# Haar levels and last synthesis sums of half 1's images moved to GpSimd, inverse deviations and LayerNorm rows to ScalarE

## The chip, the cores and the metric

The kernel runs on one NeuronCore of a Trainium2 chip. The metric is device time in microseconds (us) of one execution. Five engines work side by side: TensorE (PE), VectorE (DVE), ScalarE (ACT), GpSimd (POOL) and SyncE (SP), which here only issues transfers. Each runs its own list of instructions in order, and they meet at semaphores.

## The reference, cut

Eight images of 256x256 go through three stages. The input `x` keeps its shape.

```python
# 1. three levels of Haar analysis; each level splits into a (average), h, v, d
details = []
for _ in range(3):
    cur, h, v, d = _dwt2(cur); details.append((h, v, d))
aw  = sigmoid(cur.reshape(B, -1) @ Wa + ba)
rec = cur * aw
for (h, v, d), (Wd, bd) in zip(reversed(details), params):
    w = softmax(flat(h, v, d) @ Wd + bd)              # three weights of an image and level
    rec = _idwt2(rec, h * w[0], v * w[1], d * w[2])
# 2. a state-space mixer on rows of 256 channels
h = rec + mixer(layernorm(rec))       # softplus, cumulative sums, projections, biases bc + bd
# 3. a quantised feed-forward part
h = h + ffn(layernorm(h))             # scales come from a maximum over all of x
```

`layernorm` is `(x - mean) / sqrt(var + 1e-5)` along a row.

## The kernel before

The images are split into two halves of four images. A half lies on 128 partitions, each with R = 8 rows of C = 256 values. The halves are worked one behind the other on every engine, so that half 1's analysis overlaps half 0's synthesis.

- **Analysis.** VectorE does half 0's three Haar levels (`analyse_level`: `across` adds and subtracts columns, `down` rows). For half 1 it does the first level alone (`across_second`, `down_second`, in two pairs of steps that stand in the gaps of half 0's softmax). Levels 2 and 3 of half 1 are made by TensorE with `ident` and `minus_ident` (`haar_level`, 7 matmuls each) and copied out by ScalarE (`haar_level_out`).
- **Band weights.** TensorE transposes the bands (`bands_transposed`), ScalarE copies them out (`bands_out`), TensorE forms dot products (`finest_dots`, `coarse_dots`), VectorE picks and sums (`own_strips`), TensorE adds over partitions (`logits`), VectorE and ScalarE make the softmax (`shifted_logits`, `softmax_exp`, `band_weights`).
- **Synthesis.** `synthesise_level` on VectorE, levels 2, 1, 0. Each has two products for the low columns, two for the high columns (`syn[n]`), and two sums into the row pairs. ScalarE scales the V band (`scale_vertical`).
- **First LayerNorm.** VectorE takes `moments` (4 instructions per half) and the variance, GpSimd raises it to -0.5 (`inverse_std`), VectorE forms the shift `nmr` (`centre`). ScalarE normalises half 0's eight rows and half 1's rows 0 to 3 (`normalise`), VectorE half 1's rows 4 to 7 (`normalise_rows`). GpSimd adds the mixer's bias to `h` once the rows are read (`add_bias`, four instructions of two rows per half).
- **Mixer.** TensorE transposes the rows (for half 1 rows 4 to 7 first), projects, and forms the direct products; ScalarE computes softplus and decays, VectorE `step_size`, `state_input`, `log_decay`, `state`; `add_mix` adds into `h` with the moments of the second LayerNorm.
- **Feed-forward.** Weights are quantised (`weight_maxima`, `weight_scales`, `quantise_weights`, `clamp_weights`, `ffn_weights_out`) while the mixer runs; then follow the maximum, quantisation, the gate, up and down products and the residual.

What sets the order is the order in which each engine's program is written; an engine whose next instruction waits does nothing else. Input transfers are issued by SP and ScalarE in the first microseconds.

## Time and profile before

| | before |
|---|---|
| three runs, us | 154.51, 152.99, 154.53 (median 154.51) |
| the profiled execution, us | 153.44 |
| its span, first to last instruction, us | 151.7 |
| VectorE busy, us (share) | 130.2 (86%) |
| TensorE busy | 116.7 (77%) |
| ScalarE busy | 78.3 (52%) |
| GpSimd busy | 43.7 (29%) |
| granted TensorE clock, mean | 0.914 |

How to read it: the share of busy time is a mean over stages with different limits. The chain that ended last and the timelines of single engines tell which engine the others wait for at a place. Times in a timeline count from the span's start.

### The profile page before, as it was taken

The numbers are of one execution on the slowest core, as the hardware profiler recorded it, in microseconds if no ns is written. First come the engines' busy times: TensorE is split into PE (matmuls) and PEld (weight loads), VectorE is DVE, ScalarE is ACT, GpSimd is POOL, SyncE is SP. The second block draws the span as 40 slices with busy tenths as digits, with TensorE's granted clock in tenths as the row PEclk, the third lists the DMA queues.
The fourth block names the chain that finished last, engine by engine and source line by source line (L and its number), as shares of the span: only waits on it lengthen the run. The fifth ranks groups of instructions, "written<-read, shape, count | busy, mean of one in ns | idle before, by whom it ended". The sixth has DMA issues, their size and how long they took to land.

```text
span 151.7 us, 1953 instructions
## 1 busy us (share of the span) xinstructions
PE 116.7 (77%) x655; PEld 78.7 (52%) x660; DVE 130.2 (86%) x257; ACT 78.3 (52%) x143; POOL 43.7 (29%) x58
## 2 busy tenths in 40 slices
PE   0659839997779972999999903968999998799710
PEld 0649737896355451864888803334545433475400
DVE  0799599963599999999999999859989898999991
ACT  4004107103296642076398079977999990794000
POOL 6631000000400099950000404000766570005720
PEclk9999955999758999599999995599999999999996
DMA  4999700000000000000000000000000000001176
GB/s 110 385 367 402 327 4 6 0 0 0 0 0 0 0 6 0 0 0 0 0 0 4 0 0 2 0 0 0 2 4 0 0 0 0 0 4 69 73 230 181
DMA packets 3035, 8.26 MB, mean 54 GB/s; under 512 B 466, under 2 KB 722, under 8 KB 2898
## 3 DMA queue, kind: packets, MB, share of 16 engines
q1 hardware_dynamic: 2738, 7.62, 14.1%
q10 hardware_dynamic: 288, 0.52, 0.9%
q8 instruction: 5, 0.08, 0.2%
q14 instruction: 4, 0.03, 0.1%
HBM read 6.05 MB, written 2.10 MB: 54 GB/s over the span
## 4 chain that ended last, share of the span: by engine, by line
DVE 51%; PE 21%; ACT 11%; issue 10%; DMA 3%; POOL 2%; ACTq 0%; DVEq 0%; POOLq 0%
PE bank L471 6%; PE bank L414 4%; PE bank L444 4%; DVE middle L1223 4%; DVE state_mem L1230 3%; DVE stats L987 3%; DVE wabs L1027 3%; DVE amax L1196 3%; DVE raw L1255 3%; PE bank L419 3%; DMA early<-in_x 3%; ACT early L773 3%; DVE early L1005 3%; ACT raw L874 3%; ACT state_mem L867 2%
## 5 line engine op out<-in xcount | busy, mean ns | idle before, releaser
L389 POOL TENSOR_TENSOR rstd<-var,minus_half 128x8 f32<-128x8 f32 x4 | 6.8, 1702 | 61.7 <-DVE var L993 61.7
L614 PE MATMUL bank<-state_mem,wqT 128*128 128x512 bf16 x78 | 18.2, 379 | 0.8 <-DVE state_mem L1186 0.6
L401 POOL TENSOR_TENSOR early<-raw,state_mem 128x512 f32<-128x512 f32 x10 | 13.0, 1298 | 18.3 <-ACT raw L874 18.3
L773 ACT ACTIVATE early<-h,nmr,rstd 128x256 f32<-128x256 f32 x25 | 12.8, 587 | 6.7 <-DVE nmr L998 6.7
L558 PE MATMUL bank<-mixer_w,early 128*128 128x256 f32 x64 | 16.0, 407 | 0.0
L867 ACT ACTIVATE state_mem<-bank,gscale 128x512 f32<-128x512 f32 x22 | 15.1, 752 | 1.2 <-PE bank L614 1.0
L627 PE MATMUL bank<-wqT,middle 128*128 128x256 bf16 (+1 forms) x96 | 12.8, 274 | 2.4 <-DVE middle L1223 2.4
L419 PE MATMUL bank<-restart,ident 128*128 128x512 bf16 x47 | 13.6, 440 | 1.2 <-DVE var L993 0.9
L558 PEld LDWEIGHTS bank<-mixer_w,early 128*128 128x128 f32 x64 | 12.9, 207 | 3.0 <-issue 1.1
L1196 DVE TENSOR_REDUCE amax<-early 128x1 f32<-128x1024 f32 x11 | 13.3, 1212 | 0.4 <-POOL early L401 0.3
L614 PEld LDWEIGHTS bank<-state_mem,wqT 128*128 128x128 bf16 x80 | 7.4, 98 | 10.0 <-DVE early L1204 1.1
L627 PEld LDWEIGHTS bank<-wqT,middle 128*128 128x128 bf16 (+1 forms) x96 | 8.3, 97 | 7.2 <-DVE middle L1223 4.0
L383 POOL TENSOR_TENSOR h<-h,bias 128x512 f32<-128x512 f32 x8 | 11.5, 1469 | 0.3 <-DVE early L1005 0.3
L880 ACT ACTIVATE raw<-early,ainv 128x512 int16<-128x512 f32 x14 | 8.7, 709 | 4.8 <-DVE ainv L1219 4.8
L414 PE MATMUL bank<-ident,early 128*128 128x128 f32 x32 | 7.4, 368 | 4.9 <-DVE early L1005 3.9
L987 DVE BATCH_NORM_STATS2 stats<-h 128x6 f32<-128x512 f32 x16 | 10.7, 696 | 0.3
L726 ACT ACTIVATE early<-bank 128x512 f32<-128x512 f32 x8 | 4.4, 593 | 12.8 <-PE bank L414 12.8
L1204 DVE SCALAR_TENSOR_TENSOR early<-bank,gscale,state_mem 128x512 f32<-128x512 f32 x12 | 8.8, 743 | 0.9 <-ACT state_mem L867 0.9
L406 POOL TENSOR_TENSOR early<-state_mem,h 128x512 f32<-128x512 f32 x4 | 5.5, 1385 | 14.3 <-DVE state_mem L1230 14.3
L419 PEld LDWEIGHTS bank<-restart,ident 128*128 128x128 bf16 x50 | 5.4, 112 | 7.5 <-issue 3.3
L471 PE MATMUL bank<-wT,early 128*128 128x96 f32 x48 | 9.2, 352 | 0.0
L414 PEld LDWEIGHTS bank<-ident,early 128*128 128x128 f32 x32 | 5.2, 184 | 7.6 <-DVE early L1005 4.9
(148 smaller groups left out, 244.8 us busy)
## 6 DMA issues: line engine op xcount, KB each, us to landing
out<-early SPq DMA_DIRECT2D x7, 256.0 KB, 2.8
early<-in_x SPq DMA_DIRECT2D x1, 1024.0 KB, 9.0
wT<-in_dot_weights SPq DMA_DIRECT2D x1, 784.0 KB, 7.0
raw<-in_gate_rows SPq DMA_DIRECT2D x1, 768.0 KB, 10.6
raw<-in_up_rows SPq DMA_DIRECT2D x1, 768.0 KB, 11.9
raw<-in_down_rows SPq DMA_DIRECT2D x1, 768.0 KB, 13.2
early<-in_x ACTq DMA_DIRECT2D x2, 256.0 KB, 4.9
early<-in_x SPq DMA_DIRECT2D x2, 256.0 KB, 4.7
```

The source lines that it names most:

```text
L383: nc.gpsimd.tensor_tensor(rows, rows, bias[:, :].unsqueeze(1).to_broadcast([P, 2, C]), ALU.add).then_inc(biased, 1)
L401: nc.gpsimd.tensor_tensor(act[:, u, :], up_s[:, m % UPS, :], silu[:, u % SIL, :], ALU.mult).then_inc(pool_act_ready, 1)
L414: return nc.tensor.transpose(dst, src, eye)
L419: nc.tensor.matmul(into[:, :], ident16[:, :], restart[:, 0:PAIR // 2].bitcast(bf16), start=True, stop=True)
L471: nc.tensor.matmul(own(half, 0)[:, 0:3 * S], bandT[:, half, 4 * b + r, :], wT1[:, b, :, r::4], start=(b + r == 0), stop=(b == 2 and r == 3 ...
L558: nc.tensor.matmul(own(half, MIX[n])[:, i * C:(i + 1) * C], xnT[:, half, c, (2 * n + i) * P:(2 * n + i + 1) * P], wd_t[:, c, :], start=(i ...
L614: last = nc.tensor.matmul(dst[:, :], w, xqT[:, k, c, :], start=(c == 0), stop=(c == CH - 1))
L627: return nc.tensor.matmul(down_bank(n, i)[:, i * C:(i + 1) * C], act_q[rows, unit_of[t, k], q * P:(q + 1) * P], wdT[rows, t, :], start=sta ...
L773: nc.scalar.activation(xn[:, half, r, :], h[:, half, r, :], ACT.Identity, bias=nmr[:, norm, half, r:r + 1], scale=rstd[:, norm, half, r:r ...
L867: nc.scalar.activation(silu[:, u % SIL, :], bank[2 * (u % 3)][:, :], ACT.Silu, scale=gscale[:, 0, t:t + 1]).then_inc(silu_ready, 1)
L987: return seq.mark(nc.vector.bn_stats(stats[:, norm, half, 2 * n:2 * n + 2, :].rearrange("p r k -> p (r k)"), h[:, half, 2 * n:2 * n + 2, : ...
L1196: nc.vector.tensor_reduce(amax[:, m:m + 1], act[:, 2 * m:2 * m + 2, :].rearrange("p a t -> p (a t)"), AX.X, ALU.max, apply_absolute_value= ...
```

## The change

It moves work between engines in the first 75 us, and one small step later on.

- **GpSimd** gets `analyse_second`: of half 1 the high columns of level 1 (one subtraction 128x1024, then V and D, 128x512 each), and, from VectorE's band A, levels 2 and 3 (12 instructions of 128x256 to 128x32). It also gets `high_columns(half)`: for the finest level of synthesis the two 128x512 sums of the scaled V and D bands, for both halves. The bias rows are now added behind `high_columns(0)`; `high_columns(1)` stands behind half 0's `add_bias`. `add_bias` now waits row pair by row pair. The power for 1/std goes.
- **VectorE** keeps the low columns of half 1's level 1 (`across_second`, `low_second`), and the gate weights' maximum moves ahead of half 0's strips. The finest level's two products for the high columns, the variances, and half 1's rows 4 to 7 of the first LayerNorm go.
- **ScalarE** gets 1/std as Ln and Exp (`inverse_std`), all eight rows of half 1, and a scaling of the D band (`dband`). `coefficients` moves behind `xn_out(0)`.
- **TensorE** loses both Haar levels; eight of half 1's transposes move ahead of half 0's logits.

```diff
+            def analyse_second():
+                add = nc.gpsimd.tensor_tensor
+                pool.wait_ge(x_in[-1], 16)
+                src = xt[:, 1, :, :]
+                seq.link(add(lohi1[0][:, 1, :, :], src[:, :, 0::2], src[:, :, 1::2], ALU.subtract))
+                dst = band[0][:, 1, :, :].rearrange("p b (r c) -> p b r c", c=C // 2)
+                for op, b in ((ALU.add, V_), (ALU.subtract, D_)):
+                    add(dst[:, b, :, :], lohi1[0][:, 1, 0::2, :], lohi1[0][:, 1, 1::2, :], op).then_inc(high_bands, 1)
+                pool.wait_ge(low_bands, 1)
+                for n in (1, 2):
+                    lh = lohi1[n]
+                    src = band[n - 1][:, 1, A_, :].rearrange("p (r c) -> p r c", r=R >> n)
+                    dst = band[n][:, 1, :, :].rearrange("p b (r c) -> p b r c", c=C >> (n + 1))
+                    seq.mark(add(lh[:, 0, :, :], src[:, :, 0::2], src[:, :, 1::2], ALU.add))
+                    seq.link(add(lh[:, 1, :, :], src[:, :, 0::2], src[:, :, 1::2], ALU.subtract))
+                    for op, lo in ((ALU.add, A_), (ALU.subtract, H_)):
+                        for k in range(2):
+                            add(dst[:, lo + k, :, :], lh[:, k, 0::2, :], lh[:, k, 1::2, :], op).then_inc(coarse_bands, 1)
...
+            def high_columns(half):
+                pool.wait_ge(v_ready, 4 * half + 4)
+                v, d = (w[:, half, :].rearrange("p (r c) -> p r c", c=C // 2) for w in (vband[0], dband))
+                for odd, op in enumerate((ALU.add, ALU.subtract)):
+                    nc.gpsimd.tensor_tensor(syn[0][:, 1, odd::2, :], v, d, op).then_inc(high_ready, 1)
...
-                pool.wait_ge(xn_ready, half * ACT_ROWS[0] + ACT_ROWS[half])
...
                 for n in range(R // 2):
+                    pool.wait_ge(xn_ready, half * R + 2 * n + 2)
...
-            inverse_std(0)
-            inverse_std(1)
             add_bias(0)
+            high_columns(1)
             add_bias(1)
-            inverse_std(2)
-            inverse_std(3)
...
+            def inverse_std(norm, half):
+                sc.wait_ge(stats_ready, norm * HALVES + half + 1)
+                seq.link(nc.scalar.activation(var[:, norm, half, :], stats[:, norm, half, :, 2], ACT.Ln, bias=eps[:, :],
+                                              scale=1.0 / C))
+                nc.scalar.activation(rstd[:, norm, half, :], var[:, norm, half, :], ACT.Exp, scale=-0.5).then_inc(rstd_ready, 1)
...
             softplus(0)
             decay_rate(0)
-            normalise(0, 1, range(ACT_ROWS[1]))
+            inverse_std(0, 1)
+            normalise(0, 1, range(R))
             decays(0)
...
+            inverse_std(1, 0)
             normalise(1, 0, range(R))
+            inverse_std(1, 1)
             ffn_weights_out(range(3))
...
-            second = across_second()
+            seq.wait(across_second())
+            low_second(ALU.add, A_)
+            low_second(ALU.subtract, H_)
+            weight_maxima(0)
             own_strips(0)
-            seq.wait(second)
-            down_second(ALU.subtract, H_)
             shifted_logits(0)
-            down_second(ALU.add, A_).then_inc(bands[1], 1)
             band_weights(0)
...
             centre(0, 1)
-            normalise_rows(0, 1, range(ACT_ROWS[1], R))
             state_input(0)
             log_decay(0)
-            weight_maxima(0)
+            weight_maxima(1)
             state(0)
-            weight_maxima(1)
```

VectorE's list from half 1's first step to half 0's softmax, before (`picked` and `part` are the strips, `zc` the logits, `ez` their exponentials, `middle` holds the bands):

```order
L922 TENSOR_TENSOR early<-early 128x1024
L923 TENSOR_TENSOR early<-early 128x1024
L936 CAST ident<-ident 128x128
L938 TENSOR_TENSOR picked<-bank,strip_mask 128x320
L940 TENSOR_REDUCE part<-picked 128x10
L929 TENSOR_TENSOR middle<-early 128x512 x2
L947 TENSOR_SCALAR zc<-bank 128x1
L948 TENSOR_REDUCE top<-bank 128x3
L949 TENSOR_TENSOR zc<-bank,top 128x9
L929 TENSOR_TENSOR middle<-early 128x512 x2
L956 TENSOR_SCALAR den<-ez 128x1
```

The same place of the changed kernel (`state_mem` holds the low columns, `wabs` takes the gate weights' maximum):

```order
L924 TENSOR_TENSOR state_mem<-early 128x1024
L929 TENSOR_TENSOR middle<-state_mem 128x512 x2
L1030 TENSOR_REDUCE wabs<-raw 128x6
L935 CAST ident<-ident 128x128
L937 TENSOR_TENSOR picked<-bank,strip_mask 128x320
L939 TENSOR_REDUCE part<-picked 128x10
L946 TENSOR_SCALAR zc<-bank 128x1
L947 TENSOR_REDUCE top<-bank 128x3
L948 TENSOR_TENSOR zc<-bank,top 128x9
L955 TENSOR_SCALAR den<-ez 128x1
```

One 128x1024 step and two 128x512 steps have gone, nothing stands between the strips, the logits and the softmax, and the maximum stands ahead of the strips.

GpSimd's list between its constants and the feed-forward part, before:

```order
L374 TENSOR_TENSOR bias<-bias_rows 128x256
L389 TENSOR_TENSOR rstd<-var,minus_half 128x8 x2
L383 TENSOR_TENSOR h<-h,bias 128x512 x8
L389 TENSOR_TENSOR rstd<-var,minus_half 128x8 x2
L401 TENSOR_TENSOR early<-raw,state_mem 128x512 x10
```

The same place of the changed kernel (L380 to L393 are half 1's analysis, L402 the high columns, L414 the bias additions):

```order
L380 TENSOR_TENSOR state_mem<-early 128x1024
L383 TENSOR_TENSOR middle<-state_mem 128x512 x2
L389 TENSOR_TENSOR state_mem<-middle 128x256
L390 TENSOR_TENSOR state_mem<-middle 128x256
L393 TENSOR_TENSOR middle<-state_mem 128x128 x4
L389 TENSOR_TENSOR state_mem<-middle 128x64
L390 TENSOR_TENSOR state_mem<-middle 128x64
L393 TENSOR_TENSOR middle<-state_mem 128x32 x4
L402 TENSOR_TENSOR early<-middle,state_mem 128x4x128 x2
L407 TENSOR_TENSOR bias<-bias_rows 128x256
L414 TENSOR_TENSOR h<-h,bias 128x512 x4
L402 TENSOR_TENSOR early<-middle,state_mem 128x4x128 x2
```

The four powers have gone, and half 1's high columns stand behind half 0's four bias additions.

## Rows read from the trace of the kernel before

**Rows 1.** The page, part 4: the chain by engine.
```profile
DVE 51%; PE 21%; ACT 11%; issue 10%; DMA 3%; POOL 2%; ACTq 0%; DVEq 0%; POOLq 0%
```

**Rows 2.** Timeline of VectorE, 12 to 29 us: start, us, engine, line, operation, [idle<-releaser].
```profile
12.97 0.75 DVE L895 TENSOR_TENSOR early<-middle 128x64 f32<-128x64 f32 x1
13.64 0.21 DVE L896 TENSOR_TENSOR early<-middle 128x64 f32<-128x64 f32 x1
...
14.42 1.23 DVE L922 TENSOR_TENSOR early<-early 128x1024 f32<-128x1024 f32 x1
...
18.43 0.49 DVE L938 TENSOR_TENSOR picked<-bank,strip_mask 128x320 f32<-128x320 f32 x1 [1.51 <-PE bank L482]
...
19.36 1.28 DVE L929 TENSOR_TENSOR middle<-early 128x512 f32<-128x512 f32 x2
...
27.86 0.75 DVE L977 SCALAR_TENSOR_TENSOR early<-middle,wts 128x512 f32<-128x512 f32 x1
```

**Rows 3.** Timeline of VectorE, 36 to 61 us.
```profile
36.54 0.49 DVE L938 TENSOR_TENSOR picked<-bank,strip_mask 128x320 f32<-128x320 f32 x1 [3.53 <-PE bank L482]
...
40.80 0.17 DVE L998 SCALAR_TENSOR_TENSOR nmr<-stats,rstd 128x8 f32<-128x8 f32 x1 [1.50 <-POOL rstd L389]
...
48.02 1.23 DVE L981 TENSOR_TENSOR h<-early 128x1024 f32<-128x1024 f32 x1
...
50.41 2.51 DVE L987 BATCH_NORM_STATS2 stats<-h 128x6 f32<-128x512 f32 x4
...
53.89 1.33 DVE L1056 TENSOR_TENSOR state_mem<-state_mem 128x512 f32<-128x512 f32 x1
...
55.33 5.07 DVE L1005 TENSOR_SCALAR early<-h,rstd,nmr 128x256 f32<-128x256 f32 x4
```

**Rows 4.** Timeline of GpSimd, and its bias line (ns min/median/max).
```profile
12.90 0.73 POOL L374 TENSOR_TENSOR bias<-bias_rows 128x256 f32<-128x256 f32 x1 [3.75 <-DMA bias_rows<-in_row_params]
...
54.81 5.43 POOL L383 TENSOR_TENSOR h<-h,bias 128x512 f32<-128x512 f32 x4
60.54 6.07 POOL L383 TENSOR_TENSOR h<-h,bias 128x512 f32<-128x512 f32 x4 [0.30 <-DVE early L1005]
...
L383 POOL TENSOR_TENSOR h<-h,bias x8: 1272/1313/2190, 54.8 to 65.3; 128x512 f32<-128x512 f32 x8
```

**Rows 5.** Timeline of VectorE, 64 to 96 us.
```profile
64.16 1.74 DVE L1027 TENSOR_REDUCE wabs<-raw 128x6 f32<-128x1536 f32 x1
65.82 1.33 DVE L1078 TENSOR_TENSOR state_mem<-state_mem 128x512 f32<-128x512 f32 x1
...
73.31 1.27 DVE L1056 TENSOR_TENSOR state_mem<-state_mem 128x512 f32<-128x512 f32 x1
...
78.31 0.68 DVE L1078 TENSOR_TENSOR state_mem<-state_mem 128x512 f32<-128x512 f32 x1
...
94.48 1.06 DVE L1005 TENSOR_SCALAR early<-h,rstd,nmr 128x256 f32<-128x256 f32 x3
```

**Rows 6.** Timeline of ScalarE, 23 to 72 us.
```profile
23.03 1.23 ACT L744 ACTIVATE middle<-middle,wts 128x32 f32<-128x32 f32 x3 [1.74 <-DVE wts L960]
...
35.42 0.19 ACT L721 ACTIVATE acol<-acol 128x1 f32<-128x1 f32 x1
...
43.11 3.04 ACT L773 ACTIVATE early<-h,nmr,rstd 128x256 f32<-128x256 f32 x6
...
55.25 0.72 ACT L800 ACTIVATE state_mem<-state_mem,acol 128x512 f32<-128x512 f32 x1 [2.60 <-DVE state_mem L1056]
...
71.24 0.63 ACT L793 ACTIVATE state_mem<-state_mem 128x512 f32<-128x512 f32 x1
```

**Rows 7.** The chain in order of time: start, us, what.
```profile
92.05 1.82 ACT wqT L764 x2
```

**Rows 8.** The issue of half 1's input; DMA issues (last column: us to landing).
```profile
2.18 0.56 SPq L322 DMA_DIRECT2D early<-in_x  x1
...
early<-in_x SPq DMA_DIRECT2D x1, 1024.0 KB, 9.0
```

More of the change, by code:

```diff
@@ L139, in build_tower @@
         acol = sb("acol", [P, 5])
+        lohi1 = [state_mem.take([P, 2, R >> n, C >> (n + 1)]) for n in range(3)]
+        state_mem.clear()
         za = state_mem.take([P, HALVES, PAIR])
@@ L423, in spread @@
                 return transpose(dst, column.to_broadcast([P, P]), ident[:, :])
-            def haar_level(n):
-                rows, width = R >> n, C >> (n + 1)
-                pe.wait_ge(minus_ready, 1)
-                if n == 1:
-                    pe.wait_ge(bands[1], 1)
-                    pe.wait_ge(bT_ready[0], 4)
-                else:
-                    pe.wait_ge(haar_out, n - 1)
-                src = band[n - 1][:, 1, A_, :].rearrange("p (r c) -> p r c", r=rows)
-                dst = own(0, n + 1)[:, 0:2 * rows * width].rearrange("p (b r c) -> p b r c", b=4, c=width)
-                terms = (((0, 0), ident, slice(0, 4)),
-                         ((0, 1), ident, slice(0, 4, 2)), ((0, 1), minus_ident, slice(1, 4, 2)),
-                         ((1, 0), ident, slice(0, 2)), ((1, 0), minus_ident, slice(2, 4)),
-                         ((1, 1), ident, slice(0, 4, 3)), ((1, 1), minus_ident, slice(1, 3)))
-                for m, ((row, column), eye, to) in enumerate(terms):
-                    pixels = src[:, row::2, column::2]
-                    count = len(range(4)[to])
-                    last = nc.tensor.matmul(dst[:, to, :, :], eye[:, :],
-                                            pixels.unsqueeze(1).to_broadcast([P, count, rows // 2, width]),
-                                            start=(m == 0), stop=(m == len(terms) - 1), skip_group_check=True)
-                last.then_inc(haar_psum, 1)
             def bands_transposed(half, first, end):
@@ L971, in synthesise_level @@
                 dst = syn[n]
[L972 removed]
+                if n:
+                    vert = vband[n][:, half, :].rearrange("p (r c) -> p r c", c=width)
                 for odd, w in enumerate((wts, wneg)):
[L974 to L978 removed]
+                    last = stt(dst[:, 0, odd::2, :], bandv[:, H_, :, :], w[:, half, 3 * n:3 * n + 1], avg, ALU.mult, ALU.add)
+                    step = seq.n
+                    if n == 0 and odd:
+                        step = seq.mark(last)
+                if n:
+                    dve.wait_ge(v_ready, 4 * half + 3 - n)
+                    for odd, w in enumerate((wts, wneg)):
+                        step = seq.mark(stt(dst[:, 1, odd::2, :], bandv[:, D_, :, :], w[:, half, 3 * n + 2:3 * n + 3], vert,
+                                            ALU.mult, ALU.add))
+                else:
+                    dve.wait_ge(high_ready, 2 * half + 2)
                 seq.wait(step)
@@ L1091, in add_mix @@
                     dve.wait_ge(mix_added, half * R // 2 + n + 1)
-                    step = moments(1, half, n)
-                return step
+                    moments(1, half, n)
             def maximum(half, k, rows):
@@ L1126, in _ @@
             for n in range(R // 2):
-                step = moments(0, 1, n)
-            variances(0, 1, step)
+                moments(0, 1, n)
             small_coefficients()
@@ L1146, in _ @@
             add_mix(0, (1,))
[L1147 to L1148 removed]
+            add_mix(0, (2, 3))
             clamp_weights(1)
@@ L1152, in _ @@
             centre(1, 0)
-            step = add_mix(1, (1, 2, 3))
-            variances(1, 1, step)
-            dve.wait_ge(xn_ready, sum(ACT_ROWS) + R)
+            add_mix(1, (1, 2, 3))
+            dve.wait_ge(xn_ready, 3 * R)
             maximum(0, 0, slice(0, R)).then_inc(xmax_ready, 1)
```

109 lines of the change are left out of this document (45 added, 64 removed).

## The prediction

> **What bounds the kernel now.** I read the chain that ended last first: VectorE holds 51% of it [rows 1]. Then I read VectorE's timeline from the input to the second LayerNorm, for the stretch that the change rewrites. Up to about 53 us VectorE works almost alone on the path, with three holes: 1.51 us before the strips of half 0, 3.53 us before those of half 1 (TensorE's Haar levels of half 1 stand ahead of its dot products) and 1.50 us for GpSimd's power [rows 2, 3]. So this stretch is VectorE's time plus 6.5 us of waits, and the change has to be judged by what it does to VectorE's queue. The profiled execution took 153.44 us, 1.74 us more than its span of 151.7.
>
> **What a GpSimd operation costs VectorE.** GpSimd adds 128x256 in 0.73 us and 128x512 in 1.27 us at least [rows 4], so 0.54 us per 256 elements; 128x1024, which no row has, is then estimated at 2.36 us. Its stride of two is unpriced: none of VectorE's Haar rows is slower for it, and the stride in VectorE's 73.31 row against 78.31 makes 1.27 of 0.68 us [rows 5], so 2.36 to 4.4 us; I take 2.36, since the step is the Haar one.
> More important is what it does to VectorE. At 12.97 a 64-wide addition of two SBUF tensors took 0.75 us, its twin behind it 0.21; it ended at 13.72, just after GpSimd's sum of the bias rows (12.90 to 13.63) [rows 2, 4]. At 65.82 a 128x512 product took 1.33 us beside GpSimd's last bias addition (it ended at 66.61), and 0.68 at 78.31 with GpSimd idle [rows 4, 5]. Four row normalisations took 5.07 us beside four bias additions, three later ones 1.06 [rows 3, 4, 5]: (5.07 - 4 x 0.353) / 4 = 0.91 us lost for each GpSimd operation. The two take turns. Price to VectorE, when it has such work: 0.54 us for 128x256, 0.91 for 128x512, 0.91 + 2 x 0.54 = 2.0 for 128x1024.
> The Trainium skill (SBUF — State Buffer, section Who interferes with whom) says that a VectorE instruction with two SBUF inputs contends with a GpSimd instruction that reads SBUF, and that whoever is first keeps the shared port for the whole instruction. The rows agree that one waits for the other, and differ on the length: read to the letter a turn costs the whole 1.27 us, not 0.91, and the sum below would be 160.3 instead of 156.6.
>
> **Stage 1, to the shift of half 0's LayerNorm (nmr).** Half 1's image lands at 2.18 + 9.0 = 11.2 us [rows 8], and GpSimd idles since 9.15 (3.75 us before 12.90) [rows 4]. Its high half (128x1024, then V and D, 128x512 each) thus falls on VectorE's levels 2 and 3 of half 0, all additions of two SBUF tensors: 2.0 + 2 x 0.91 = 3.8 us. The bias sum leaves this place (-0.54). VectorE begins half 1 at 14.42 + 3.3 = 17.7.
> From 14.42 to the end of nmr at 40.97 it had 26.55 us, 6.54 of them idle, so 20.0 of work [rows 2, 3]. Removed: the high subtraction (1.2, by its twin at 14.42), two of the four 128x512 steps (1.25), two of the last level's products (1.4), the variance (0.1). Added: the gate weights' maximum, 1.74 us at 64.16 [rows 5], now ahead of half 0's strips. Work: 17.8. Holes: the 1.51 us are gone, since VectorE comes late; the 3.53 us are gone, since TensorE no longer has the Haar levels ahead of half 1's dots. New: the logits of half 0, whose time two of the 128x512 steps filled (1.28 us at 19.36), now an open wait of about 1.15; 0.3 us for the exponential; 0.15 for Ln and Exp, two ACTIVATEs of about 0.19 [rows 6] with a handover, mostly behind half 1's logits. That is 1.6. Beside the synthesis of half 0 GpSimd runs two 128x512 columns and the bias sum: 2 x 0.91 + 0.54 = 2.4 us. Its coarse levels fall beside the maximum (a reduction of one tensor, about its usual length beside GpSimd at 64.16) and PSUM work: nothing. Sum: 17.7 + 17.8 + 1.6 + 2.4 = 39.5; waits come in whole operations, so I take 40.0, about 1 us earlier than before.
>
> **Stage 2, to the end of half 1's moments.** Before: 52.92 [rows 3]. Now the four bias additions of half 0 stand ahead of half 1's high columns in GpSimd's queue, and they follow ScalarE's rows: two rows by 41.05, then four scalings (1.23 us for three, and 0.6) to 42.9, then six rows of 0.51 us to 45.95 [rows 6]. Alone GpSimd would finish the second addition at 45.2, the fourth at 47.7, the two columns at 50.3. VectorE reaches the columns after 48.02 - 40.97 - 1.4 = 5.65 us of work, at 45.65, plus six turns of 0.91: 51.1. The last two sums, at 48.02 before, thus begin between 50.3 and 52; I take 51.5. They and the moments last 4.9 us (48.02 to 52.92): 56.4, **3.5 us later**.
>
> **Stage 3, to the step size of half 1.** VectorE's four rows go (5.07 us). But ScalarE's queue has Ln and Exp behind the decay rate, which waits for VectorE's step size: 56.4 + 2.3 (53.89 + 1.33 - 52.92) + 0.72 + 0.6 = 60.0. Then eight rows of 0.51: 64.1, where the last row came at 55.33 + 5.07 = 60.40. TensorE needs rows 4 to 7 first. From the last row to the end of softplus(1) it took 71.87 - 60.40 = 11.47 us [rows 3, 6], through transposes, direct products, projections and three ACTIVATEs, none of which changes: 75.6. VectorE took it up at 73.31 [rows 5], 1.44 us late; now it is free by about 71.3 and waits (before, 20.4 us from 52.92 to 73.31; less 5.07 of rows and 1.74 of the maximum, plus 1.3 of wait for nmr: 14.9): 75.6 - 73.31 = **2.3 us later**. So 5 us freed on VectorE end in a wait for ScalarE's rows.
>
> **Stage 4.** Behind that the order is as before. Ln and Exp of the last LayerNorm stand in ScalarE's queue ahead of the weight copies, and these are on the chain [rows 7]: 0.45 us. GpSimd's power hid behind a maximum there. Sum: 2.3 + 0.45 = 2.75, so 153.44 + 2.75 = 156.2 by the profiled execution. The three runs have a median of 154.51 (1.07 above it); all four average 153.87, and I set the forecast there: 156.6.
>
> **The rivals.**
> *No blocking.* If VectorE's sums didn't wait for GpSimd: VectorE is at half 1 at 13.9, nmr at 13.9 + 17.8 + 1.6 = 33.3, the columns end 10.3 us behind it (GpSimd's own chain), moments at 48.5, 4.4 us earlier than before; -4.4 - 1.2 + 0.45 = -5.2, so 148.7. For it: GpSimd has much idle time and the removed hole of 3.53 us is real. Against it: three pairs of rows. 12%.
> *Cheaper turns.* At half the price (VectorE slips in two short operations per turn) nmr is at 36.9, GpSimd's own chain decides (36.9 + 10.3 + 4.9 = 52.1), the change is 0.8 us ahead there and -0.8 - 1.2 + 0.45 = -1.6 at the end: 152.3. It turns from slower to faster where stage 1 loses 1.5 us less than the 6.2 I count (three quarters of the price). For it: in levels 2 and 3 operations are short; against it: the 0.75 us row is of just this kind. 23%.
> *Dearer turns.* Whole instructions held, as the letter of the rule: +1.1 and +0.9 in stage 1, +1.7 in stage 2, 160.3; or a strided subtraction at 4.4 us: 158.6. 10%.
>
> **How the numbers follow.** My forecast has 55%, with 155.0 to 158.3 as its own range. With the cheaper turns and half of the dearer it holds over 8 in 10: 151.9 to 159.6. A measurement of this kernel tells about 1% from no change. Slower by over 1%: 52% of mine and the dearer 10%, 62%. Within 1%: 3% of mine and most of the cheaper turns, 20%. Faster: 18%.
>
> **What would show it.** Right: levels 2 and 3 of half 0 end near 17.7 instead of 14.4; GpSimd's two columns of half 1 start after 48; half 1's moments end near 56; VectorE idles some 4 us before the second step size, released by ScalarE. Wrong: additions in levels 2 and 3 of usual length beside GpSimd's; nmr well before 39 us; or ScalarE's eight rows no later than VectorE's were.

## The result, and the profile after

The changed kernel took 155.73, 155.74, 156.97 and 157.79 us, median 156.36; four runs of the kernel before have a median of 153.96. The ratio is 1.0144 (95% interval 1.0075 to 1.0213): **1.4% slower**, where 156.6 us was forecast. The profiled execution took 155.74 us with a span of 154.0, 2.3 us above the span of before; the forecast sum said 2.75.

| | before | forecast | after |
|---|---|---|---|
| half 1's first Haar step starts, us | 14.42 | 17.7 | 17.63 |
| nmr of half 0 | 40.80 | 40.0 | 39.99 |
| half 1's moments end | 52.92 | 56.4 | 57.00 |
| nmr of half 1 | 55.07 | 60.0 | 60.21 |
| step size of half 1 | 73.31 | 75.6 | 76.20 |
| maximum of all inputs (gmax) | 99.93 | +2.75 | 102.28 |
| span | 151.7 | +2.75 | 154.0 |
| VectorE busy / GpSimd busy | 130.2 / 43.7 | | 132.1 / 51.3 |
| mean granted TensorE clock | 0.914 | | 0.879 |

Work was taken from VectorE, and it is busier than before (the time for which an operation is held counts as busy). Its timeline after the change shows how (start, us, engine, line, operation, tiles and shape, and in brackets the idle time ahead and who ended it):

```profile
11.58 2.11 DVE L898 TENSOR_TENSOR early<-middle 128x256 f32<-128x256 f32 x1
13.73 2.95 DVE L903 TENSOR_TENSOR middle<-early 128x128 f32<-128x128 f32 x4
...
20.11 1.75 DVE L1030 TENSOR_REDUCE wabs<-raw 128x6 f32<-128x1536 f32 x1
...
27.68 1.37 DVE L981 SCALAR_TENSOR_TENSOR early<-middle,wts 128x128 f32<-128x128 f32 x1
28.97 1.37 DVE L981 SCALAR_TENSOR_TENSOR early<-middle,wneg 128x128 f32<-128x128 f32 x1
...
37.11 0.47 DVE L937 TENSOR_TENSOR picked<-bank,strip_mask 128x320 f32<-128x320 f32 x1
...
39.99 0.17 DVE L1001 SCALAR_TENSOR_TENSOR nmr<-stats,rstd 128x8 f32<-128x8 f32 x1 [0.31 <-ACT rstd L769]
...
49.70 1.64 DVE L974 SCALAR_TENSOR_TENSOR early<-middle,wts,early 128x512 f32<-128x512 f32 x1
...
52.10 1.23 DVE L987 TENSOR_TENSOR h<-early 128x1024 f32<-128x1024 f32 x1
...
60.21 0.17 DVE L1001 SCALAR_TENSOR_TENSOR nmr<-stats,rstd 128x8 f32<-128x8 f32 x1 [1.22 <-ACT rstd L769]
...
76.20 1.28 DVE L1059 TENSOR_TENSOR state_mem<-state_mem 128x512 f32<-128x512 f32 x1 [4.26 <-ACT state_mem L794]
```

And GpSimd's:

```profile
11.48 1.93 POOL L380 TENSOR_TENSOR state_mem<-early 128x1024 f32<-128x1024 f32 x1 [2.33 <-DMA early<-in_x]
13.49 2.63 POOL L383 TENSOR_TENSOR middle<-state_mem 128x512 f32<-128x512 f32 x2
...
27.54 2.65 POOL L402 TENSOR_TENSOR early<-middle,state_mem 128x512 f32<-128x512 f32 x2 [3.08 <-ACT state_mem L738]
...
47.92 2.87 POOL L402 TENSOR_TENSOR early<-middle,state_mem 128x512 f32<-128x512 f32 x2
```

Read the two together. While GpSimd subtracts 128x1024 from 11.48 to 13.41, VectorE's subtraction of 11.58 (0.42 us in the kernel before) ends at 13.69. The two 128x128 products at 27.68 and 28.97, 0.35 us each elsewhere, last as long as GpSimd's two columns beside them. But the reduction at 20.11 keeps its 1.75 us although GpSimd is adding then. The three holes of [rows 2, 3] are gone or small (none ahead of half 1's strips at 37.11, 0.31 ahead of nmr); in their place stand 0.86 us ahead of half 0's logits (at 24.04, for TensorE), 1.22 us for ScalarE's decay rate, Ln and Exp at 60.21, and 4.26 us at 76.20.

### The profile page after: what moved, and what is told of

Its sections match the earlier page's. It is cut to its first block, busy times and chain, and to the rows that moved or that the text cites. A ratio compares the mean times of both kernels' runs of the same rounds, so it can differ in the third digit from the quotient of the medians.

```text
span 154.0 us, 1913 instructions
## 1 busy us (share of the span) xinstructions
PE 115.1 (75%) x632; PEld 77.1 (50%) x632; DVE 132.1 (86%) x242; ACT 82.4 (54%) x154; POOL 51.3 (33%) x73
## 4 chain that ended last, share of the span: by engine, by line
DVE 55%; ACT 16%; PE 14%; issue 9%; DMA 3%; POOL 1%; DVEq 0%; ACTq 0%; POOLq 0%
DVE early L974 4%; ACT early L774 4%; DVE middle L903 4%; DVE early L981 4%; DVE middle L1220 4%; DVE state_mem L1227 3%; PE bank L437 3%; DVE stats L993 3%; PE bank L558 3%; DVE amax L1193 3%; DVE raw L1252 3%; DMA early<-in_x 3%; ACT raw L876 2%; DVE early L898 2%; PE bank L442 2%
## 5 line engine op out<-in xcount | busy, mean ns | idle before, releaser
L414 POOL TENSOR_TENSOR h<-h,bias 128x512 f32<-128x512 f32 x8 | 11.1, 1413 | 22.7 <-ACT early L774 22.7
L774 ACT ACTIVATE early<-h,nmr,rstd 128x256 f32<-128x256 f32 x29 | 14.8, 589 | 2.2 <-DVE nmr L1001 2.0
L627 PE MATMUL bank<-wqT,middle 128*128 128x256 bf16 (+1 forms) x96 | 14.3, 299 | 1.0 <-DVE middle L1220 1.0
L442 PE MATMUL bank<-restart,ident 128*128 128x512 bf16 x50 | 14.6, 448 | 0.2 <-DVE stats L993 0.2
L474 PE MATMUL bank<-wT,early 128*128 128x96 f32 x48 | 10.2, 381 | 3.4 <-ACT early L725 3.4
L437 PE MATMUL bank<-ident,early 128*128 128x128 f32 x32 | 6.8, 351 | 7.9 <-ACT early L774 7.8
L627 PEld LDWEIGHTS bank<-wqT,middle 128*128 128x128 bf16 (+1 forms) x96 | 9.3, 106 | 6.3 <-DVE middle L1220 2.0
L474 PEld LDWEIGHTS bank<-wT,early 128*128 128x128 f32 x48 | 9.6, 278 | 3.6 <-ACT early L725 3.6
```

The costliest lines, as they stand in the source:

```text
L414: nc.gpsimd.tensor_tensor(rows, rows, bias[:, :].unsqueeze(1).to_broadcast([P, 2, C]), ALU.add).then_inc(biased, 1)
L437: return nc.tensor.transpose(dst, src, eye)
L442: nc.tensor.matmul(into[:, :], ident16[:, :], restart[:, 0:PAIR // 2].bitcast(bf16), start=True, stop=True)
L474: nc.tensor.matmul(own(half, 0)[:, 0:3 * S], bandT[:, half, 4 * b + r, :], wT1[:, b, :, r::4], start=(b + r == 0), stop=(b == 2 and r == 3 ...
L627: return nc.tensor.matmul(down_bank(n, i)[:, i * C:(i + 1) * C], act_q[rows, unit_of[t, k], q * P:(q + 1) * P], wdT[rows, t, :], start=sta ...
L774: nc.scalar.activation(xn[:, half, r, :], h[:, half, r, :], ACT.Identity, bias=nmr[:, norm, half, r:r + 1], scale=rstd[:, norm, half, r:r ...
```

## The experiments

All are of this kernel or the kernel before with small edits. A ratio is to the kernel before, run beside it. The times in us that the verdicts use are of one profiled execution each. The four runs of the changed kernel differ by up to 2.1 us, so a few tenths between two rows decide nothing:

| kernel | nmr(0) | half 1's moments end | nmr(1) | step size(1) | gmax | span | ratio (95%) |
|---|---|---|---|---|---|---|---|
| before | 40.80 | 52.92 | 55.07 | 73.31 | 99.93 | 151.7 | 1 |
| after | 39.99 | 57.00 | 60.21 | 76.20 | 102.28 | 154.0 | 1.0144 (1.0075 to 1.0213) |
| x1_hold | 38.07 | 55.07 | 58.28 | 73.42 | 100.78 | 152.6 | 1.0027 (0.9978 to 1.0077) |
| x2_cols | 38.07 | 54.28 | 57.50 | 73.02 | 100.57 | 152.3 | 1.0000 (0.9955 to 1.0044) |
| x6_turns | 36.66 | 52.90 | 56.12 | 71.02 | 98.26 | 150.0 | 0.9916 (0.9872 to 0.996) |
| x3_group | 40.17 | 57.20 | 60.41 | 74.88 | 101.20 | 152.9 | 1.0025 (0.9976 to 1.0075) |
| x4_rows | 39.70 | 56.72 | 59.93 | 72.73 | 100.20 | 151.9 | 1.0017 (0.9978 to 1.0056) |
| s1_std | 38.63 | 54.91 | 58.12 | 72.85 | 99.57 | 151.3 | 1.0018 (0.9969 to 1.0067) |
| x5_warm | 38.24 | 54.49 | 57.70 | 73.58 | 99.16 | 151.1 | 0.9958 (0.992 to 0.9997) |
| c1_all | 37.38 | 49.64 | 52.90 | 66.44 | 93.76 | 145.5 | 0.9548 (0.9503 to 0.9593) |
| c2_grp | 36.21 | 48.47 | 50.42 | 64.48 | 89.97 | 144.3 | 0.951 (0.946 to 0.9559) |
| c3_rows | 36.13 | 48.39 | 50.36 | 67.66 | 93.14 | 147.6 | 0.9728 (0.9676 to 0.9779) |

### The turns by themselves: d1_reads and d2_writes

Two kernels add work to the kernel before whose results nothing uses. It starts when the band weights of half 0 are there, so that VectorE's synthesis of half 0 runs beside it.

```diff
+            pool.wait_ge(wts_ready, 1)
+            for t in [a[:, k, :] for a in (za, sp, relu) for k in range(2)]:
+                seq.mark(nc.gpsimd.tensor_tensor(t, xt[:, 0, 0:2, :].rearrange("p r c -> p (r c)"),
+                                                 xt[:, 0, 2:4, :].rearrange("p r c -> p (r c)"), ALU.add))
+            seq.wait(seq.n)
```

That is d1_reads: six additions of 128x512. d2_writes has six memsets of 128x1024 at the same place:

```diff
+            for t in (za, sp, relu, alog, eup, bbar):
+                seq.mark(nc.gpsimd.memset(t[:, :, :].rearrange("p h n -> p (h n)"), 0.0))
+            seq.wait(seq.n)
```

> The kernel before, with six extra GpSimd additions of two 128x512 SBUF tensors (their results are used by nobody) behind the bias sum, started when half 0's band weights are ready, beside VectorE's synthesis of half 0. Turns: each costs VectorE 0.9 to 1.05 us, so half 0's first moments come at about 37.3 instead of 31.7; the hole of 3.53 us takes most of it and half 1's strips come about 2 us later than 36.5, as does the end. Rival, no blocking: moments at 31.7, everything as before.

d1_reads took 156.34 us in its one run. VectorE's timeline:

```profile
22.89 0.17 DVE L966 TENSOR_TENSOR wts<-ez,rscl 128x9 f32<-128x9 f32 x1
...
23.24 1.27 DVE L970 TENSOR_SCALAR wneg<-wts 128x9 f32<-128x9 f32 x1
24.54 1.21 DVE L980 SCALAR_TENSOR_TENSOR early<-middle,wts,avg 128x32 f32<-128x32 f32 x1
...
30.67 0.22 DVE L989 TENSOR_TENSOR early<-early 128x64 f32<-128x64 f32 x1
...
38.06 1.30 DVE L993 BATCH_NORM_STATS2 stats<-h 128x6 f32<-128x512 f32 x2
```

GpSimd's:

```profile
23.20 7.46 POOL L378 TENSOR_TENSOR state_mem<-early 128x512 f32<-128x512 f32 x6 [9.31 <-DVE wts L966]
```

Six additions, and behind each VectorE got exactly one of its small operations through (0.17 to 0.25 us when alone): 1.2 to 1.3 us each. From the weights to the first moments it took 38.06 - 22.89 = 15.17 us, where the kernel before took 31.69 - 22.82 = 8.87: 6.3 us, **1.05 us for each GpSimd addition**, the upper end of what was expected.

> The kernel before with six GpSimd memsets of 128x1024 put where d1_reads had its six additions: they start with half 0's synthesis, about 23.2 us, and write into buffers that are not yet in use, without reading anything. Theory: a turn is taken only by a GpSimd operation that reads SBUF. Then half 0's first moments start where they do in the kernel before (31.69 us, within 0.3), VectorE's operations have their usual lengths, and the time is that of before within 0.5 us. Rival: any GpSimd operation on SBUF takes turns. Then the first moments start 4 to 6.5 us later, as in d1_reads (38.06), and the time is 2 to 3 us longer.

d2_writes took 155.18 us in its one run. VectorE's timeline:

```profile
23.82 1.08 DVE L968 TENSOR_SCALAR avg<-middle,rscl 128x32 f32<-128x32 f32 x1
23.97 0.94 DVE L969 TENSOR_SCALAR wneg<-wts 128x9 f32<-128x9 f32 x1
24.96 0.25 DVE L979 SCALAR_TENSOR_TENSOR early<-middle,wts,avg 128x32 f32<-128x32 f32 x1
...
33.27 1.31 DVE L992 BATCH_NORM_STATS2 stats<-h 128x6 f32<-128x512 f32 x2
```

GpSimd's:

```profile
23.91 5.46 POOL L378 MEMSET state_mem<- 128x1024 f32 x6 [10.06 <-DVE wts L965]
```

Only the first memset (0.91 us) held VectorE up; beside the other five its products have their usual 0.25 us. From the weights (23.61) to the first moments it took 9.66 us, 0.8 above the kernel before. The first moments do lie 1.6 us late, but half of that was there before the memsets: half 0's strips started 0.85 us later than in [rows 2]. So the theory's 31.69 us (within 0.3) was missed, but beside VectorE's products and sums only the reading operations take turns. The two operations that the first memset held are a kind (TENSOR_SCALAR) that the other five did not meet; whether that is the reason, no run tried.

### The same turns in the changed kernel: x1_hold, x2_cols, x6_turns

x1_hold lets GpSimd begin half 1's high half only when VectorE has finished its own Haar steps, and transposes the bands in that order:

```diff
                 pool.wait_ge(x_in[-1], 16)
+                pool.wait_ge(low_bands, 2)
-            bands_transposed(1, 0, 8)
+            bands_transposed(1, 0, 4)
             logits(0)
-            bands_transposed(1, 8, 12)
+            bands_transposed(1, 4, 12)
```

> The changed kernel, with GpSimd's high half of half 1 held back until VectorE has written the low bands (and TensorE's transposes of V moved behind half 0's logits, so that they don't hold these up). Turns: levels 2 and 3 of half 0 run at their usual length, VectorE begins half 1 at about 13.9 us instead of 17.6, nmr of half 0 comes near 37 instead of 40, and the execution is 2.5 to 3.3 us shorter than the changed kernel (ratio to before about 0.995). Rival, VectorE doesn't wait for GpSimd but for its own chain there: nmr stays near 40 and the time stays at the changed kernel's.

Levels 2 and 3 have their lengths of before again, and half 1 starts at 13.77 instead of 17.63; 1.9 us of these 3.9 arrive at nmr (38.07, where about 37 was expected), and the ratio is 1.0027 and not 0.995. Three rows of its VectorE timeline show where the rest goes:

```profile
16.25 1.75 DVE L1031 TENSOR_REDUCE wabs<-raw 128x6 f32<-128x1536 f32 x1
...
19.50 0.49 DVE L938 TENSOR_TENSOR picked<-bank,strip_mask 128x320 f32<-128x320 f32 x1 [1.04 <-PE bank L486]
...
23.10 0.39 DVE L963 TENSOR_SCALAR avg<-middle,rscl 128x32 f32<-128x32 f32 x1
```

The strips now wait 1.04 us for TensorE's dot products, which VectorE's lateness had hidden, and GpSimd's small coarse operations, pushed back, fall beside the coarse synthesis (the average, 0.24 us after the change, takes 0.39). The maximum at 16.25 keeps its length beside GpSimd's 128x1024 subtraction (16.48 to 18.38).

x2_cols gives the high columns back to VectorE; ScalarE no longer scales the diagonal band, GpSimd adds no columns, and VectorE's step (the last three lines) serves the finest level too:

```diff
-            high_columns(0)
...
-            high_columns(1)
...
-                nc.scalar.activation(dband[:, half, :], band[0][:, half, D_, :], ACT.Copy,
-                                     scale=wts[:, half, 2:3]).then_inc(v_ready, 1)
...
+                for odd, w in enumerate((wts, wneg)):
+                    step = seq.mark(stt(dst[:, 1, odd::2, :], bandv[:, D_, :, :], w[:, half, 3 * n + 2:3 * n + 3], vert,
+                                        ALU.mult, ALU.add))
```

> The changed kernel, with the finest level's two high products back on VectorE for both halves, and without the scaled D band. Turns: GpSimd's columns cost VectorE more than the 1.4 us that they take from it, so nmr of half 0 comes 0.5 to 0.8 us earlier than at 40.0, half 1's moments end 1 to 2 us earlier than 57.0, and the execution is 1 to 1.5 us shorter than the changed kernel (ratio to before about 1.005). Rival, the columns are a gain of 1.4 us for each half and the loss lies elsewhere: half 1's moments end near 59.5 and the execution is 2 to 3 us longer than the changed kernel.

VectorE does two more products of 0.74 us per half and is **1.9 us earlier** at nmr and 2.7 at the end of half 1's moments: giving the work away had cost more than the work. That is more than the 0.5 to 0.8 and 1 to 2 us expected. For half 0, 2.5 us of turns (27.68 to 31.2 after the change) and a wait of 0.51 ahead of the last two sums go, and 1.4 of products come; the other 0.3 us were there before (half 1's first step starts at 17.32 instead of 17.63).

x6_turns has both edits.

> The changed kernel with both edits of x1_hold and x2_cols: GpSimd's high half held behind VectorE's own Haar steps of half 1, and the high columns of both halves on VectorE again. GpSimd's bias additions of half 0 still stand beside half 1's synthesis. Theory: the turns add up, so the gains do: nmr(0) at 36.0 to 36.8 (39.99 in the changed kernel), half 1's moments end at 52.0 to 53.0 (57.00), ratio to before 0.985 to 0.994 (part of it given back in the keep-warm matmuls). Rival: one edit's gain is the other's (half 0's strips wait for TensorE's dot products anyway): nmr(0) at 37.5 to 38.1, moments end 54 or later, ratio 0.997 to 1.003.

The gains add up in most part: nmr at 36.66, 3.3 us earlier than in the changed kernel, and with a ratio of 0.9916 the kernel is 0.8% faster than before. The rival (one edit's gain is the other's) fell.

### Rows of half 1: x3_group and x4_rows

x3_group changes only the order in which half 1's rows are transposed, rows 0 to 3 first:

```diff
-        GROUPS = ((0, 1), (1, 0))
+        GROUPS = ((0, 1), (0, 1))
```

> The changed kernel, with TensorE and ScalarE taking half 1's rows 0 to 3 first instead of rows 4 to 7. If the wait for ScalarE's eight rows is what VectorE's second step size ends up waiting for: transposes of half 1 start near 61 instead of 63 us, the step size of half 1 near 73.8 instead of 76.2, and the execution is about 2.3 us shorter than the changed kernel (ratio to before about 1.0). Rival, TensorE's direct products and projections at the lower clock decide, whichever rows come first: the step size stays near 76 and the time stays.

At the step size 1.3 us came (74.88) where 2.4 were expected; the ratio, 1.0025, is the one expected. x4_rows undoes the move of the rows for half 1 (the added line is VectorE's, behind half 1's nmr):

```diff
-            normalise(0, 1, range(R))
+            normalise(0, 1, range(R // 2))
...
+            normalise_rows(0, 1, range(R // 2, R))
```

> The changed kernel with one part undone: VectorE again normalises rows 4 to 7 of half 1, behind its nmr, and ScalarE rows 0 to 3. Theory: the eight rows on ScalarE (60.41 to 64.45) are what half 1's transposes wait for; with four on each engine the last is there at 62.0 to 62.5, 2 us earlier. As in x3_group, TensorE's direct products at the low clock take a part of it: step size(1) at 74.2 to 75.0 instead of 76.20, the end 1.0 to 1.7 us earlier, ratio to before 1.000 to 1.007. Rival: VectorE's rows meet GpSimd's bias additions and the log decay waits behind them, so nothing is gained: step size(1) at 76 or later, ratio 1.012 to 1.020.

It brought 3.5 us at the step size, more than either theory said. The theory counted to the last row of all (62.21 here), but TensorE starts with rows 4 to 7, and VectorE has these ready at 60.13 + 1.38 = 61.51, 2.9 us before ScalarE's 64.45. TensorE's timelines, first of the changed kernel, then of x4_rows:

```profile
63.03 2.81 PE L437 MATMUL bank<-ident,early 128*128 128x128 f32 x8 [7.67 <-ACT early L774]
65.63 3.56 PE L558 MATMUL bank<-mixer_w,early 128*128 128x256 f32 x8
69.02 1.04 PE L437 MATMUL bank<-ident,early 128*128 128x128 f32 x8
```

```profile
60.60 2.29 PE L440 MATMUL bank<-ident,early 128*128 128x128 f32 x8 [5.53 <-DVE early L1014]
62.69 2.98 PE L564 MATMUL bank<-mixer_w,early 128*128 128x256 f32 x8
65.51 1.04 PE L440 MATMUL bank<-ident,early 128*128 128x128 f32 x8
```

TensorE starts 2.4 us earlier and also gets through the first group in 4.91 us (60.60 to 65.51) instead of 5.99. Half of this 1.1 us is in the transposes (2.29 instead of 2.81 us), whose rows come 0.35 us apart instead of 0.50; the other half is in the projections (2.98 instead of 3.56). The clock's rows, in stretches of 2 us (length, busy time of PE with instructions, granted clock, DMA share), show those at a different clock; the changed kernel, then x4_rows:

```profile
60.00:62.00 2.00, 0.00 (x0) 0.50 0.00 0
...
66.00:68.00 2.00, 2.00 (x6) 0.50 0.03 8
68.00:70.00 2.00, 2.00 (x12) 0.75 0.00 0
```

```profile
60.00:62.00 2.00, 1.40 (x5) 0.50 0.00 0
...
64.00:66.00 2.00, 2.00 (x11) 0.78 0.03 8
```

In both TensorE had idled since about 55 us and was granted half the clock (1.2 of 2.4 GHz) when the rows came. In the changed kernel that lasts until past 68 us, in x4_rows, where VectorE's four rows are there within 1.38 us, it ends some 4 us sooner. x3_group, whose transposes start at 61.27, 0.7 us behind x4_rows, has a first group as long as the changed kernel's (to 67.28, 6.01 us) and still had 0.50 until 68 us, so that its second transposes took 1.46 us instead of 1.04: of the 1.8 us by which it started earlier, 1.3 were left. What in the three made the clock rise when it did, these rows don't show. VectorE's four rows took 1.38 us in x4_rows, not the 5.07 of [rows 3]: half 0's bias additions, which stood beside them before, were done by then.

### 1/std alone: s1_std

The kernel before, with GpSimd's four powers replaced by ScalarE's Ln and Exp (the first two of each shown):

```diff
-            inverse_std(0)
-            inverse_std(1)
             add_bias(0)
             add_bias(1)
...
             coefficients()
+            sc.wait_ge(consts, 1)
+            inverse_std(0, 0)
             softmax_exp(1)
...
             decay_rate(0)
+            inverse_std(0, 1)
```

> The kernel before with one part of the change alone: 1/std by ScalarE's Ln and Exp, at the places in ScalarE's queue that the change gives them, and VectorE's variance gone; Haar levels and rows as before. Theory: the part is worth 1.2 us at nmr(0) (39.5 to 39.8 instead of 40.80), loses that at nmr(1), where Ln and Exp stand behind the decay rate, which waits for the step size (nmr(1) within 0.4 us of before), and costs 0.45 us ahead of the weight copies: span 151.4 to 152.6, ratio 0.996 to 1.006. Rival: this part is a gain that the other parts hide; then the time is at least 1.2 us shorter, ratio at most 0.992.

The time is as the theory said (ratio 1.0018), by a way it did not say: nmr(1), expected within 0.4 us of before, is 3.05 later. GpSimd's timeline:

```profile
44.14 7.16 POOL L383 TENSOR_TENSOR h<-h,bias 128x512 f32<-128x512 f32 x4 [30.24 <-ACT early L771]
```

VectorE's:

```profile
47.98 2.19 DVE L984 TENSOR_TENSOR h<-early 128x1024 f32<-128x1024 f32 x1
...
58.12 0.17 DVE L998 SCALAR_TENSOR_TENSOR nmr<-stats,rstd 128x8 f32<-128x8 f32 x1 [1.22 <-ACT rstd L766]
58.33 1.38 DVE L1005 TENSOR_SCALAR early<-h,rstd,nmr 128x256 f32<-128x256 f32 x4
```

In the kernel before, half 1's power stood ahead of half 0's four bias additions in GpSimd's queue and kept them back until 54.81 [rows 4]. With it gone they run at 44.14, beside the last level of half 1's synthesis, and take their four turns there (1.2 us of 128x1024 sums become 2.2 and 2.3). GpSimd pays too: its four additions take 7.16 us, not four times the 1.27 of [rows 4]. Of the 3.05 us, 2.0 are there at the end of half 1's moments; the rest comes from the wait of 1.22 us for Ln and Exp behind the decay rate. VectorE's rows, beside which the additions stood before, drop from 5.07 to 1.38 us. nmr(0) is 2.2 us earlier, where 1.0 to 1.3 were expected (0.8 of it is there already at half 1's strips, 35.74, ahead of the edit), and the step size 0.5. The turns had only moved.

### The filler matmuls: x5_warm

x2_cols with fewer of the matmuls that TensorE runs ahead of the maximum of all inputs:

```diff
-        WARM_NORM, WARM_PROJECT, WARM_FFN, WARM_DOWN, WARM_SCALE = 10, 4, 14, 16, 3
+        WARM_NORM, WARM_PROJECT, WARM_FFN, WARM_DOWN, WARM_SCALE = 10, 4, 6, 16, 3
```

> x2_cols with WARM_FFN 6 instead of 14, the filler matmuls that TensorE runs ahead of the gate's maximum. In x2_cols the maximum of all inputs waits 2.40 us for TensorE, which works these off at granted clock 0.50. Theory that the fillers are only a delay there: eight fewer save 2.4 us at that place and the span is 2.0 to 2.4 us shorter than the 152.3 of x2_cols (ratio to before 0.985 to 0.988). Rival, that they buy the clock: the maximum comes 2 us earlier, but the first gate products then run at granted clock 0.50 to 0.6 for 2 to 4 us, and the span is within 0.7 us of 152.3 (ratio 0.996 to 1.005).

gmax of x2_cols, then of x5_warm:

```profile
100.57 0.29 DVE L1154 TENSOR_REDUCE gmax<-bank 128x1 f32<-128x128 f32 x1 [2.40 <-PE bank L435]
```

```profile
99.16 0.29 DVE L1154 TENSOR_REDUCE gmax<-bank 128x1 f32<-128x128 f32 x1 [0.42 <-PE bank L435]
```

It waited 0.42 us instead of 2.40, and came 1.4 us earlier although the step size was 0.6 later; the span is 1.2 us shorter, a result between the two theories. The ratios of the two kernels (0.9958 and 1.0000) overlap in their intervals, so their difference is seen in the profiles alone.

### Together: c1_all, c2_grp, c3_rows

c1_all joins x1_hold, x2_cols and x3_group with three more moves:

```diff
-            weight_maxima(0)
             own_strips(0)
+            weight_maxima(0)
...
-            inverse_std(1, 1)
-            ffn_weights_out(range(3))
+            ffn_weights_out(range(2))
+            inverse_std(1, 1)
+            ffn_weights_out((2,))
...
             def add_bias(half):
+                if half == 0:
+                    pool.wait_ge(delta_ready, 1)
```

> The changed kernel with all that the runs so far point to: GpSimd's high half held behind VectorE's own Haar steps, the high columns on VectorE again, half 0's bias additions held until VectorE's step size of half 0, rows 0 to 3 of half 1 transposed first, the gate weights' maximum behind half 0's strips, and Ln and Exp of the last half behind two weight copies. Theory: what the change loses is the turns and their consequences. Then nmr(0) is at 34.5 to 36.5 (39.99 in the changed kernel, 40.80 before), half 1's moments end at 47.5 to 49.5 (57.00, 52.92), step size(1) at 67 to 70 (76.20, 73.31), and the time is 147 to 150.5 us, ratio to before 0.955 to 0.98. Rival: the gain ahead of the projections is given back in TensorE's products and keep-warm matmuls at the low clock, as it partly was in x1_hold and x3_group: moments early as above, step size(1) at 70 to 72, and the time 151 to 153 us, ratio 0.98 to 0.995.

**146.47 us, 4.5% faster than before**, and a little faster than the 147 to 150.5 expected. Nothing of the gain ahead of the projections was lost: half 1's moments end 7.4 us earlier than in the changed kernel, the step size comes 9.8 us earlier. nmr(0) misses its range by 0.9 (half 1's moments theirs by 0.1): VectorE waited 3.12 us for TensorE ahead of half 0's strips, a place that the maximum had filled:

```profile
19.48 0.49 DVE L937 TENSOR_TENSOR picked<-bank,strip_mask 128x320 f32<-128x320 f32 x1 [3.12 <-PE bank L486]
```

c2_grp puts the maximum back, Ln and Exp of half 1 ahead of the decay rate, and uses 6 fillers:

```diff
             softplus(0)
+            inverse_std(0, 1)
             decay_rate(0)
-            inverse_std(0, 1)
```

> c1_all with three edits: the gate weights' maximum back ahead of half 0's strips (in c1_all VectorE waited 3.12 us there), Ln and Exp of half 1 ahead of the decay rate instead of behind it (VectorE waited 1.23 us for them), and WARM_FFN 6. Theory: nmr(0) at 36.2 to 36.8 (37.38 in c1_all), half 1's moments end at 48.4 to 49.0 (49.64), nmr(1) at 50.3 to 51.2 (52.90), the maximum of all inputs waits under 1 us for TensorE (2.25), time 143.5 to 145.3 us, ratio 0.933 to 0.945. Rival: behind nmr(1) VectorE is the bound, with GpSimd's eight bias additions taking turns there, so the 2 us don't reach step size(1) (65.8 or later, 66.44 in c1_all) and only the fillers gain: 145.3 to 146.3 us.

**145.89 us, ratio 0.951.** Each place came as forecast (nmr(1) at 50.42, gmax waits 0.42 us), but the time did not: 143.5 to 145.3 us was expected. gmax is 3.8 us earlier than in c1_all, the span only 1.2. The time lies in the rival's range, though not for the rival's reason (it had the step size at 65.8 or later; it came at 64.48). TensorE's first gate products show it; c1_all, then c2_grp:

```profile
96.93 1.89 PE L615 MATMUL bank<-state_mem,wqT 128*128 128x512 bf16 x8 [0.56 <-DVE state_mem L1176]
```

```profile
93.51 3.59 PE L615 MATMUL bank<-state_mem,wqT 128*128 128x512 bf16 x8 [0.52 <-DVE state_mem L1176]
```

The same eight products take 3.59 us instead of 1.89; the granted clock of 92 to 98 us is 0.50 in c2_grp, and 1.00 from 94 us on in c1_all, so it looks as if the fillers bought the clock there: c3_rows, with six too, has 3.60 us for these products. It is not shown by itself, since no run has c2_grp with 14 fillers, and in x5_warm six had been enough (1.00 from 98 us on). By their ratios c1_all and c2_grp are the same within their intervals.

c3_rows is c2_grp with x4_rows' edit in place of x3_group's.

> c2_grp with x4_rows' edit (VectorE normalises rows 4 to 7 of half 1) in place of x3_group's order. In x4_rows this brought step size(1) forward by 3.47 us (76.20 to 72.73), because GpSimd's bias additions of half 0 were done by then. Here they run beside it. Theory: VectorE's rows meet the additions and take 2.5 to 5 us instead of 1.38, VectorE is the bound there, and step size(1) is no earlier than in c2_grp: 0 to 1.5 us slower than c2_grp. Rival: TensorE's transposes are still the bound, and the time is 1 to 2 us below c2_grp's.

The direction of the theory held, and more: 3.4 us above c2_grp, where 0 to 1.5 were expected. The edit that won 3.5 us in the changed kernel loses here, since half 0's bias additions, held back in these kernels, now run beside VectorE's four rows:

```profile
50.54 5.25 DVE L1007 TENSOR_SCALAR early<-h,rstd,nmr 128x256 f32<-128x256 f32 x4
```

## Why the prediction was right, step by step

**The price of a turn** carried it. The prediction took 0.91 us for a 128x512 operation and gave 1.27 as the other reading (a whole instruction). The runs show 1.05 (d1_reads) and 1.0 (the 128x128 products at 44.20 and 45.48 after the change, 1.36 less 0.35): between them, nearer to the first. x1_hold, x2_cols and x6_turns show that the turns made up the loss up to half 1's moments. They are not the only loss: with all turns left in, x4_rows alone brings the ratio back to 1.0017, so the move of the rows to ScalarE costs about as much as the whole measured loss, and what the change gains elsewhere hides a part of both.

**Stage 1** was right in its sum and its terms: levels 2 and 3 lost 3.7 us (2.11 less 0.42 and 2.95 less 0.90; 3.8 forecast), the synthesis of half 0 2.5 (2.4), and the hole of 3.53 us went. Two errors were small: GpSimd's 128x1024 subtraction took 1.93 us where the slope of [rows 4] gave 2.36 (its turn cost 1.7 us, not 2.0, and the two behind it 2.05, not 1.8), and a wait of 0.51 us ahead of half 0's last two sums was not in the sum. The profile puts it down to VectorE's own last product; behind the same product half 1 loses 0.10 us, and the cause stays open.

**Stage 2** came 0.6 us later than forecast (57.00, not 56.4), because six turns cost about 6.0 us and not 5.5. GpSimd's columns were there at 50.79, as the forecast chain said (50.3 or later), but VectorE was the later of the two.

**Stage 3**: nmr(1) at 60.21 (60.0), the last row at 64.45 (64.1), the step size at 76.20 (75.6), VectorE free at 71.94 (71.3) and waiting 4.26 us. The step "from the last row to the end of softplus(1) it took 11.47 us, none of which changes" held in its sum (76.17 - 64.45 = 11.72). In x4_rows, from the last of rows 4 to 7, it is 72.06 + 0.63 - 61.51 = 11.18, so the stretch changes by some tenths of a us, and most of what x4_rows gains is that these rows are there sooner. The prediction blamed ScalarE's rows for the 5 us that VectorE didn't profit from; x4_rows confirms it with 3.5 us at the step size and a ratio that falls from 1.0144 to 1.0017.

**Stage 4**: Ln and Exp of the last LayerNorm took their 0.45 us on the chain, from 94.68 to the first weight copy at 95.13, which starts 3.17 us later than before. But gmax is only 2.35 us later: **0.8 us came back**, which the prediction did not foresee. Of before, and then of after, TensorE's products ahead of its filler matmuls, the fillers, the transpose behind them, and the clock:

```profile
94.01 1.20 PE L517 MATMUL bank<-diag,ones 128*128 128x128 f32 x4 [0.39 <-ACT wqT L764]
95.43 4.36 PE L419 MATMUL bank<-restart,ident 128*128 128x512 bf16 x13 [0.22 <-issue]
99.62 0.27 PE L414 MATMUL bank<-ident,xtop 128*128 128x128 f32 x1
```

```profile
96.00:98.00 2.00, 2.00 (x7) 0.50 0.00 0
98.00:100.00 2.00, 2.00 (x11) 0.94 0.00 0
```

```profile
97.20 1.19 PE L520 MATMUL bank<-diag,ones 128*128 128x128 f32 x4 [0.46 <-ACT wqT L758]
98.18 3.94 PE L442 MATMUL bank<-restart,ident 128*128 128x512 bf16 x14
101.96 0.27 PE L437 MATMUL bank<-ident,xtop 128*128 128x128 f32 x1
```

```profile
98.00:100.00 2.00, 2.00 (x7) 0.57 0.00 0
100.00:102.00 2.00, 2.00 (x11) 1.00 0.00 0
```

The fillers stand between the maximum and the gate's products. Both kernels run 14 of them (one is missing from the records of before), so the stretch from the products ahead to the transpose behind is the one to compare: 5.61 us before, 4.76 after, and 6.21 in x2_cols (94.05 to 100.26), with the clock as shown. That is the 0.8 us; whether other executions of the two kernels would show it too, single profiles don't say. From the step size of half 1 to gmax it took 26.6 us before, 26.1 after and 27.4 to 27.6 in x1_hold, x2_cols and x4_rows. So in these three each gain ahead of it, against the changed kernel, lost about 1.4 us of the 2.8 to 3.5 that it had at the step size, and the change's loss shrank in the same place. The 2.3 us of span are thus 2.9 at the step size, less 0.55 in the stretch behind it. The forecast time came out within 0.3 us of the median with two errors of opposite sign in it: 0.6 us too little up to the step size (2.3, measured 2.9), and 1.0 too much behind it (0.45 forecast as a loss, 0.55 gained). That the two times are this close is in part luck.

Of the rivals, *No blocking* is refuted by d1_reads. *Cheaper turns* needed three quarters of the price; the turns were 10 to 15% dearer than taken. *Dearer turns* had the right sign of that error and too much of it. The part about 1/std was counted at nmr, as a wait of 1.50 us replaced by 0.15; s1_std shows that it is also this part that sets half 0's bias additions free, an effect that the prediction had in Stage 2 without saying where it came from. The rule that the prediction quoted, from the Trainium skill (SBUF — State Buffer, section Who interferes with whom), is borne out by d1_reads in its mechanism, a VectorE operation standing behind each GpSimd operation that reads; the letter of it, 1.27 us, is not quite reached (1.0 to 1.05).

## What to carry to other kernels

Before work goes to an idle engine, count what its instructions cost the busy one while they run: here a GpSimd addition of 128x512 took about 1.0 us from VectorE, more than the 0.74 us product that it saved, while beside VectorE's reduction a 128x1024 subtraction cost it nothing (x1_hold). A queue that empties sooner does not only save its own wait, it also sets free what stood behind it, so look where that will land (s1_std, c3_rows). And a gain that ends ahead of idle TensorE or its fillers is not yet a gain at the end: read the granted clock of the stretch behind it.
